# The first feed-forward call of a macaron block, driven by one planned order of work

### What is the reference?

```python
HD, M = (512, 1792)                     # x is (1, 1024, 512) float32, 32 heads of 16

def dequant_nf4(q, absmax, shape):      # blocks of 64
    w = NF4_CODE[q.reshape(-1)]
    w = w.reshape(-1, BLOCK) * absmax[:, None]
    return w.reshape(shape)

def ffn(x):
    g = jnp.einsum('bsh,mh->bsm', x, Wg)      # Wg, Wu: (M, HD), dequantized
    u = jnp.einsum('bsh,mh->bsm', x, Wu)
    return jnp.einsum('bsm,hm->bsh', silu(g) * u, Wd)

x = x + 0.5 * ffn(layernorm(x))
x = x + attention(layernorm(x))               # rope, causal, projections with bias
x = x + 0.5 * ffn(layernorm(x))               # the same weights again
```

### What does the change do?

All engines of the first call follow one list, `FFN_PLAN`. The merges of lines are done in halves of 512 columns, in place in two PSUM banks (6 and 7), by maxima alone (the negative part has its sign turned); ScalarE writes the lines A1 and B1 straight to PSUM and reads the codes as they are, so the clamp of the codes is gone. Down units 0, 1 and 2 are made during gate-and-up units 3, 6 and 9 and spilled; three weight buffers form a ring, and units that are needed again are brought back from DRAM. Unit 0's negative part is merged ahead of the norm statistics, and the normalization of the first call moves from VectorE to ScalarE. The loops of both calls are unrolled on SyncE and TensorE, and in the first call on all engines; some constants are loaded at other times and buffers lie at other addresses. The core of the diff:

```diff
-LINE_ORDER = ["p1011", "p1213", "n23", "n45", "p1415", "n01", "p89"]
-LINE_SLOT = {name: n for n, name in enumerate(LINE_ORDER)}
-LINES = len(LINE_ORDER)
-MERGES = 6
+LINE_OF = {"A1": ("n45", -1.0), "A2": ("n23", -1.0), "A3": ("n01", -1.0),
+           "B1": ("p89", 1.0), "B2": ("p1011", 1.0), "B3": ("p1213", 1.0), "B4": ("p1415", 1.0)}
+LINE_SLOT = {"A2": 0, "A3": 1, "B2": 2, "B3": 3, "B4": 4, "N": 5, "P": 6}
+SLOTS = len(LINE_SLOT)
+MERGES = 12
...
+        first_xn = at("first_xn", 152, [P, ST, E], F32)
...
+        AHEAD = {3: 0, 6: 1, 9: 2}
+        DOWN = [[0, 3, 1, 2, 4, 5, 6], [4, 5, 6, 0, 1, 2, 3]]
+
+        MADE = [0, 1]
+        for m in range(MT):
+            MADE += [m + 2] if m + 2 < MT else [m + 5]
+            if m in AHEAD:
+                MADE.append(MT + AHEAD[m])
+        MADE += [UNITS - 2, UNITS - 1]
...
+        FFN_PLAN = lines_of(0, ("A1", "A2", "A3", "B2", "B3", "B1", "B4")) + lines_of(1, ("A2", "A3", "B2"))
+        FFN_PLAN += [("neg", 0), ("stats", 0), ("rstd", 0), ("pos", 0), ("sum", 0), ("stats", 1), ("rstd", 1)]
+        FFN_PLAN += [("xn", 0), ("xn", 1), ("xturn", 0), ("xsplit", 0)]
+        for st in range(1, HT):
+            FFN_PLAN += ([("xn", st + 1)] if st + 1 < HT else []) + [("xturn", st), ("xsplit", st)]
+        FFN_PLAN += lines_of(1, ("A1",)) + [("turn", 0), ("split", 0), ("gate", 0, 0, 0), ("neg", 1)]
+        FFN_PLAN += [("xn", st) for st in range(HT, ST)] + lines_of(1, ("B3", "B4"))
+        for st in range(HT, ST):
+            FFN_PLAN += [("xturn", st), ("xsplit", st)] + (lines_of(1, ("B1",)) if st == HT + 1 else [])
+        FFN_PLAN += [("gate", 0, 0, 1), ("pos", 1), ("sum", 1)] + lines_of(2, ("A2", "A3", "A1"))
+        for m in range(MT):
+            nx = MADE.index(m + 2 if m + 2 < MT else m + 5)
+            made_last = [MT + p for slot, p in AHEAD.items() if slot == m - 2]
+            for unit in made_last:
+                FFN_PLAN += [("turn", MADE.index(unit)), ("split", MADE.index(unit))]
+            if m > 0:
+                FFN_PLAN += [("gate", m, 0, 0), ("gate", m, 0, 1)]
+            if m == MT - 1:
+                FFN_PLAN += [("hs", 0), ("hs", 1)]
+            FFN_PLAN += [("neg", nx)] + lines_of(nx, ("B2", "B1", "B3", "B4")) + [("pos", nx), ("sum", nx)]
+            FFN_PLAN += [("silu", m, 0), ("hid", m, 0)]
+            turned_next = MADE.index(m + 1 if m + 1 < MT else MT + 3)
+            if m == 0:
+                FFN_PLAN += [("gate", m, 1, 0), ("gate", m, 1, 1)]
+            FFN_PLAN += [("turn", turned_next), ("split", turned_next)]
+            if m > 0:
+                FFN_PLAN += [("gate", m, 1, 0), ("gate", m, 1, 1)]
+            FFN_PLAN += lines_of(nx + 1, ("A2", "A3", "A1")) + [("silu", m, 1)]
+            if m in AHEAD:
+                FFN_PLAN += [("neg", nx + 1)] + lines_of(nx + 1, ("B2", "B1", "B3", "B4")) + [("hid", m, 1), ("pos", nx + 1), ("sum", nx + 1)]
+                FFN_PLAN += lines_of(nx + 2, ("A2", "A3", "A1"))
+            else:
+                FFN_PLAN += [("hid", m, 1)]
+        fresh4, fresh5, fresh6 = UNITS - 3, UNITS - 2, UNITS - 1
+        FFN_PLAN += [("down", 0)] + lines_of(fresh5, ("B2", "B1", "B3", "B4")) + [("neg", fresh5), ("pos", fresh5), ("hs", 2), ("sum", fresh5)]
+        FFN_PLAN += [("down", 1), ("turn", fresh4), ("split", fresh4)] + lines_of(fresh6, ("A2", "A3", "A1", "B2", "B1"))
+        FFN_PLAN += [("hs", 3)] + lines_of(fresh6, ("B3", "B4")) + [("neg", fresh6), ("pos", fresh6), ("sum", fresh6)]
+        FFN_PLAN += [("down", 2), ("turn", fresh5), ("split", fresh5), ("hs", 4), ("down", 3), ("turn", fresh6), ("split", fresh6), ("hs", 5)]
+        FFN_PLAN += [("down", 4), ("angles", 0), ("hs", 6), ("down", 5), ("down", 6)]
...
+            load_codes(0)
+            sp.dma_start(ident[:, :], identity).then_inc(first_loaded, 16)
             sp.dma_start(xres[:, 0:HT, :], x_dram[:, 0:HT, :]).then_inc(x_loaded[0], 16)
+            load_codes(1)
             sp.dma_start(xres[:, HT:ST, :], x_dram[:, HT:ST, :]).then_inc(x_loaded[1], 16)
-            sp.dma_start(ident[:, :], identity).then_inc(first_loaded, 16)
             sp.dma_start(absmax_gu[:, 0], gate_absmax.rearrange("(t p b) -> p t b", p=P, t=MT)).then_inc(first_loaded, 16)
             sp.dma_start(absmax_gu[:, 1], up_absmax.rearrange("(t p b) -> p t b", p=P, t=MT)).then_inc(first_loaded, 16)
-            load_gate_up(1, 1, 1)
+            load_codes(2)
...
+            def line(n, name):
+
+                known, sign = LINE_OF[name]
+                a, b = NF4_LINES[known]
+                if name == "A2":
+                    act.wait_ge(t_ready, n + 1)
+                if name == "A1" and n == 0:
+                    act.wait_ge(t_ready, 1)
+                if name in ("A1", "B1"):
+                    for side in range(2):
+                        before = MERGES * n + (11 - MERGES if name == "A1" else 5) + side
+                        if before > 0:
+                            act.wait_ge(merged, before)
+                        act.activation(ps[:, 6 + side, :], t_code[:, n % 2, side * BANK:(side + 1) * BANK], ACT.Copy,
+                                       bias=sign * b, scale=sign * a).then_inc(lines_ready, 1)
+                    return
+                if n > 0:
+                    act.wait_ge(merged, MERGES * (n - 1) + {"A2": 2, "A3": 6, "B2": 8, "B3": 10, "B4": 12}[name])
+                act.activation(lines[:, LINE_SLOT[name], :], t_code[:, n % 2, :], ACT.Copy, bias=sign * b, scale=sign * a
+                               ).then_inc(lines_ready, 1)
+
...
+                if kind == "xn":
+                    st = at_item[0]
+                    if st % HT == 0:
+                        act.wait_ge(rstd_ready, st // HT + 1)
+                    act.activation(first_xn[:, st, :], xres[:, st, :], ACT.Identity, bias=shift[:, 1, st:st + 1],
+                                   scale=rstd[:, st:st + 1]).then_inc(xn_ready, 1)
...
-            def clamp_codes(s, u):
-                dve.wait_ge(t_ready, s + 1)
-                dve.tensor_scalar(t_neg[:, u, :], t_code[:, u, :], 0.0, None, ALU.min).then_inc(t_neg_ready, 1)
...
-            def merge_first(s):
-                dve.wait_ge(lines_ready, LINES * s + 2)
-                dve.tensor_tensor(slot("p1213"), slot("p1011"), slot("p1213"), ALU.max).then_inc(merged, 1)
-                dve.wait_ge(lines_ready, LINES * s + 4)
-                dve.tensor_tensor(slot("n45"), slot("n23"), slot("n45"), ALU.min).then_inc(merged, 1)
-
-            def merge_last(s, u):
-                dve.wait_ge(lines_ready, LINES * s + 5)
-                own(s, 1)
-                dve.tensor_tensor(slot("p1415"), slot("p1213"), slot("p1415"), ALU.max).then_inc(merged, 1)
-                dve.wait_ge(lines_ready, LINES * s + 6)
-                own(s, 2)
-                dve.tensor_tensor(slot("n45"), slot("n01"), slot("n45"), ALU.min).then_inc(merged, 1)
-                own(s, 4)
-                dve.scalar_tensor_tensor(slot("n01"), t_neg[:, u, :], NF4_SLOPE_67, slot("n45"), ALU.mult, ALU.min
-                                         ).then_inc(merged, 1)
-                dve.wait_ge(lines_ready, LINES * s + 7)
-                own(s, 3)
-                dve.scalar_tensor_tensor(slot("p89"), slot("p1415"), 0.0, slot("p89"), ALU.max, ALU.max
-                                         ).then_inc(merged, 1)
-
...
+            def merge_negative(n):
+
+                for side in range(2):
+                    dve.wait_ge(lines_ready, line_count(n, ("A1", side), ("A2", None)))
+                    dve.scalar_tensor_tensor(ps[:, 6 + side, :], ps[:, 6 + side, :], 0.0, slot("A2", side), ALU.max, ALU.max
+                                             ).then_inc(merged, 1)
+                for side in range(2):
+                    own(n, 1 + side)
+                    dve.scalar_tensor_tensor(ps[:, 6 + side, :], t_code[:, n % 2, side * BANK:(side + 1) * BANK], -NF4_SLOPE_67,
+                                             ps[:, 6 + side, :], ALU.mult, ALU.max).then_inc(merged, 1)
+                dve.wait_ge(lines_ready, line_count(n, ("A3", None)))
+                if n > 0:
+                    dve.wait_ge(summed, n)
+                for side in range(2):
+                    own(n, 3 + side)
+                    dve.tensor_tensor(slot("N", side), ps[:, 6 + side, :], slot("A3", side), ALU.max).then_inc(merged, 1)
+
+            def merge_positive(n):
+
+                for side in range(2):
+                    dve.wait_ge(lines_ready, line_count(n, ("B1", side), ("B2", None)))
+                    dve.scalar_tensor_tensor(ps[:, 6 + side, :], ps[:, 6 + side, :], 0.0, slot("B2", side), ALU.max, ALU.max
+                                             ).then_inc(merged, 1)
+                dve.wait_ge(lines_ready, line_count(n, ("B3", None)))
+                for side in range(2):
+                    own(n, 7 + side)
```

(227 more changed lines are left out.)

273 lines of the change are left out of this document (87 added, 186 removed).

### What did one profiled run look like?

One profiled execution on the slowest core, in us unless ns is written; L12 is line 12 of the kernel. 1 busy time (PEld: TensorE's weight loads), 2 busy tenths in 40 slices (PEclk: granted clock), 3 DMA queues, 4 the chain that ended last, 5 costly groups with the idle time before them and its releaser, 6 DMA issues.

```text
span 1003.2 us, 13587 instructions
## 1 busy us (share of the span) xinstructions
PE 878.3 (88%) x4938; PEld 638.6 (64%) x4938; DVE 636.5 (63%) x841; ACT 436.4 (43%) x548; POOL 292.3 (29%) x293
## 2 busy tenths in 40 slices
PE   1649999996678989986899999999898999999997
PEld 1437777775466868754455455554377888888885
DVE  6888999999993668765688888888055111112131
ACT  4548666666561413221466666666822011011120
POOL 5445545456663026640042333212200000000000
PEclk9979999998788999985799999999989999999999
DMA  6213333333224824339242355220020232233555
GB/s 161 90 64 126 125 125 125 125 125 105 89 100 178 310 83 160 107 114 118 56 63 31 38 66 66 40 28 2 2 84 1 95 115 84 86 123 105 190 196 181
DMA packets 38529, 102.38 MB, mean 102 GB/s; under 512 B 12479, under 2 KB 16447, under 8 KB 31295
## 3 DMA queue, kind: packets, MB, share of 16 engines
q1 hardware_dynamic: 38476, 101.69, 35.9%
HBM read 68.63 MB, written 32.65 MB: 101 GB/s over the span
## 4 chain that ended last, share of the span: by engine, by line
PE 57%; DVE 20%; issue 9%; ACT 7%; DMA 4%; POOL 1%; SPq 1%; DVEq 1%; ACTq 0%; POOLq 0%
PE ps L1414 6%; PE ps L1344 6%; PE ps L1200 6%; PE ps L1202 5%; PE ps L1201 5%; PE ps L1217 4%; PE ps L1219 4%; PE ps L1218 4%; ACT lines L660 4%; PE ps L1399 4%; DVE lines L884 3%; DVE maxima L1043 3%; DVE lines L868 2%; DVE t_neg L860 2%; DMA stack_q<-max_rows 2%
## 5 line engine op out<-in xcount | busy, mean ns | idle before, releaser
L1043 DVE TENSOR_REDUCE maxima<-ps 128x1 f32<-128x512 f32 (+3 forms) x320 | 186.2, 631 | 54.1 <-PE ps L1350 36.0
L1200 PE MATMUL ps<-xT_hi,wT 128*128 128x512 f32 x448 | 178.8, 399 | 25.6 <-DVE hid L897 19.8
L805 ACT ACTIVATE probs<-ps 128x1024 f32<-128x1024 f32 (+1 forms) x192 | 148.8, 810 | 107.5 <-PE ps L1399 105.5
L1202 PE MATMUL ps<-xT_lo,wT 128*128 128x512 f32 x448 | 175.6, 392 | 0.0
L1201 PE MATMUL ps<-xT_hi,wT 128*128 128x512 f32 x448 | 175.5, 392 | 0.0
L1344 PE MATMUL ps<-stack_k,stack_q 48*128 48x512 f32 (+3 forms) x384 | 125.7, 411 | 3.1 <-DVE maxima L1043 1.0
L897 DVE TENSOR_TENSOR hid<-silu_g,ps 128x512 f32 (+1 forms) x56 | 38.2, 682 | 126.6 <-PE ps L1202 126.6
L1200 PEld LDWEIGHTS ps<-xT_hi,wT 128*128 128x128 f32 x448 | 84.6, 189 | 51.2 <-DVE hid L897 14.2
L1217 PE MATMUL ps<-wT,hs 128*128 128x512 f32 x224 | 93.3, 417 | 25.9 <-POOL hs L365 16.4
L638 POOL TENSOR_SCALAR_AFFINE_SELECT probs<-probs 128x256 f32<-128x256 f32 x128 | 52.2, 408 | 213.1 <-ACT probs L805 210.2
L1399 PE MATMUL ps<-stack_q,stack_k 50*128 50x512 f32 (+3 forms) x384 | 98.3, 416 | 10.6 <-DMA stack_q<-max_rows 9.2
(11 more groups left out here) (108 smaller groups left out, 1413.2 us busy)
## 6 DMA issues: line engine op xcount, KB each, us to landing
wT<-weights_split SPq DMA_DIRECT2D x35, 1024.0 KB, 4.8
weights_split<-wT SPq DMA_DIRECT2D x21, 1024.0 KB, 4.9
stack_q<-qk_rows SPq DMA_DIRECT2D x42, 128.0 KB
stack_k<-qk_rows SPq DMA_DIRECT2D x42, 128.0 KB
qk_rows<-qk_hi SPq DMA_DIRECT2D x16, 256.0 KB, 2.0
qk_rows<-qk_lo SPq DMA_DIRECT2D x16, 256.0 KB, 2.0
codes<-in_L_ffn_gate_q SPq DMA_DIRECT2D x14, 256.0 KB, 4.5
codes<-in_L_ffn_up_q SPq DMA_DIRECT2D x14, 256.0 KB, 4.7
```

The lines of the kernel that those rows point to most:

```text
L805: act.activation(probs[step % 3][pair][:, :, c:HALF], ps[:, 2 * pair:2 * pair + 2, c:HALF], ACT.Exp, scale=float(D) ** -0.5).then_inc(exp_ ...
L1043: dve.tensor_reduce(maxima[:, c // BANK, st, heads[0]:heads[-1] + 1:2], ps[:, side_bank(item), 0:len(heads) * width].rearrange("p (j n) -> ...
L1200: pe.matmul(bank, w[0], xT_hi[:, kt, cols], start=kt == 0, stop=False)
L1202: ins = pe.matmul(bank, w[0], xT_lo[:, kt, cols], start=False, stop=kt == KT - 1)
```

### What were the times without the change?

| what | value |
|---|---|
| time, median of 3 runs (lowest to highest) | 1013.63 us (1008.28 to 1029.43) |
| the profiled execution's own time | 1004.95 us |
| its span in the profile | 1003.2 us |
| PE busy | 878.3 us (88%) |
| DVE busy | 636.5 us (63%) |
| ACT busy | 436.4 us (43%) |
| POOL busy | 292.3 us (29%) |
| mean granted clock of TensorE | 0.95 |

### What did the forecast say?

VectorE was taken to bound the first call, with TensorE leading after the change. Gains of 18 + 6 + 26 = 50 us, less 6 for pipeline start and bank hand-overs, led to 970 us, between 948 and 992.

### What happened to the run time?

Faster: a run takes 3.5% less time than it did.

| | before | after |
|---|---|---|
| time, median (lowest to highest), 4 runs each | 1015.77 us (1008.28 to 1029.43) | 972.82 us (970.87 to 983.83) |
| span of the profiled execution | 1003.2 us | 972.8 us |
| PE busy | 878.3 us (88%) | 874.9 us (90%) |
| DVE busy | 636.5 us (63%) | 565.4 us (58%) |
| ACT busy | 436.4 us (43%) | 446.3 us (46%) |

The ratio after to before is 0.9646, with a 95% interval of 0.9587 to 0.9706; disturbed runs are left out of it, so it is nearer to one than the ratio of the medians.

A forecast was written before the change was run, and what follows sets the result against it.

The forecast's parts named there:

- VectorE set the pace, and a half merge in PSUM costs 0.674 us: First call: VectorE bounds it; twelve 512-column PSUM merges at 0.674 us, split and two products take about 10.7 us a unit.
- TensorE takes the lead at 11.8 us a unit: Gate and up stage: 48 matmuls and eight transposes at 0.226 us take about 11.8 us; 14 units about 166 us.
- Three early down units cost a third less than their 9.3 us each: Gate and up stage: each adds 9.3 us of VectorE, about a third hidden by TensorE's slack; about 186 us, not 204.
- takes off 6 us in all: First call: 6 us deducted from the 50 us gain for pipeline start and hand-overs in shared banks 6 and 7.
- The stage starts 6 us earlier: Gate and up stage: should start about 6 us earlier because unit 0 is merged while x is awaited.
- Both down halves take 90 us in place of 116: Down halves, bounded by TensorE: 336 matmuls take 76 us; with transposes and waits 90 us instead of 116.
- Attention and the second call stay as they are: After the first call: attention and the second call were expected to be unchanged.
- The forecast of slower: First call: half merges waiting for ScalarE's line cost 1.2 us, a unit 17 us; about 1060 us in all; chance 0.05.

### Why was the prediction right in its total, and where it was not?

The time fell as forecast: 972.82 us against 970, inside 948 to 992. **The main cause is that VectorE's merges left SBUF.** With the merges put in PSUM alone, in the old order, with two weight buffers and no early units, the kernel took 974.9 us, 0.957 of before; with all the rest of the change but the merges in SBUF it took 1019.8 us, 1.004 of before.

- *VectorE set the pace, and a half merge in PSUM costs 0.674 us.* Right. Groups of half merges took 0.680 to 0.693 us on average in PSUM; in SBUF the two groups that run beside GpSimd took 1.379 and 0.925 us on average and the others 0.683 to 0.717 us. What the forecast did not name is the reason. It set the half merge against 2.92 us for a full merge in SBUF, but that was the slowest of six groups while down units were made (1.21 to 2.92 us), and the shortest full merges took no longer than two halves. The runs show what stretches them: pairs of SBUF merges took 1.28 us while GpSimd was idle and up to 4.54 us beside it. The Trainium skill, page "SBUF — State Buffer", section "Who interferes with whom", says that a VectorE instruction with two SBUF inputs contends with a GpSimd instruction that reads SBUF, and one with at most one SBUF input, outside the 2-port modes, does not. By that rule the twelve merges, with one input in PSUM each, are free of it, and the traces agree (692 ns against 1379 ns for the same first merge).
- *TensorE takes the lead at 11.8 us a unit.* Right: 11.7 us between products in the steps with one unit, 12.9 us before.
- *Three early down units cost a third less than their 9.3 us each, and the gate and up stage shrinks from 204 to 186 us (its terms give 184).* Wrong, and this is the step that failed: the stage took 205.5 us, no less than before. An early unit cost all of 9.2 us (7.0 in its step, 2.2 in the next), so the three cost 27.6 us in place of 18.6. None of it was hidden, although VectorE was idle for 6.4 of the 44.2 us in which three gate and up units and one early unit are made: in the early unit's step it merges two units ahead of the next split, and TensorE stands 5.86 us for that split and then works at a granted clock of 0.83 for 11.9 us. Whether another order would hide part of it was not tested. The other term mis-sized is the beginning: from the first split to the first product it took 21 us (29.9 to 50.8 us), where the sum counts one unit's 11.8 us and takes off 6 us in all.
- *The stage starts 6 us earlier, since unit 0 is merged while x is awaited.* It started 11.4 us earlier, but not for that reason: with the statistics put first again the split ended at 30.0 us in place of 29.9. What the traces of before and after show in its place is a normalization pair of VectorE that took 6.5 us before and has moved to ScalarE, and a first unit that is transposed after four tiles of x instead of eight; no run took these apart.
- *Both down halves take 90 us in place of 116.* Right in size: 91.1 us. But TensorE was busy for only 43.4 of the 51.2 us of the first half, with one wait of 7.8 us for GpSimd, and three of its units had been paid for in the stage before. Without early units the first call ended 4.7 us earlier, at 321.8 us, and the kernel took 970.64 us.
- *Attention and the second call stay as they are.* They took 646.3 us against 641.4 us in the profiled executions. So of the 35.3 us gained in the first call 30.4 us reached the end of the profile. The same stretch took 654.8 us with the old order and merges in PSUM, though its code is that of before: the executions differ there by themselves, and this is no cost that the change can be shown to have.

The forecast of slower, with ScalarE and VectorE handing one pair of banks to and fro at 1.2 us a half merge, did not come: in the gate and up stage VectorE waited at most 0.8 us at a time for a line of ScalarE, and its half merges took 0.69 us.

The total was met partly by luck. The forecast's terms give 50 us less 6, so 44 us; in the two profiles the first call gained 35.3 us, since the start was 5 us better than forecast, the gate and up stage 19 us worse and the down halves 1 us worse. The 43 us between the medians are more than these 35.3 us; the ratio of 0.9646 stands for about 36 us.

### What carries over to other kernels?

When VectorE bounds a stage and one of its groups has very different times in different stretches, look at what GpSimd does beside it before reordering anything: an accumulator in PSUM, with one SBUF input, kept its 0.69 us throughout. Making work early pays only if the order lets slack take it up; here the three units moved forward cost 24.3 us in the stage that made them and saved 20 us in the stage they came from, and the plan built around them was worth nothing that the merges alone had not brought (972.82 and 974.9 us). Test each part of a bundle alone: two runs, the one part alone and all but that part, settled the cause.

### What did the runs show of the hardware?

GpSimd gains too: its scaling of gate and up units took 2608 ns before and 1904 ns after, its shift of the codes 1541 and 1046 ns. With the merges put in PSUM alone these took 1904 and 1048 ns. In the changed plan with the merges in SBUF they took 1998 and 1278 ns, so the place of the merges does not explain all of it; order and length of the merges differ there too. And a half merge that reads and writes PSUM costs no more than an undisturbed one in SBUF (692 against 686 ns).

At the start of attention TensorE is granted its lower clock for a while, and for how long differs between the two profiled executions, though the code of attention is the same. Windows of before and of after, 20 us each, 10 and 14 us after the first exponential (470.1 and 436.4 us):

```profile
480.00:500.00 20.00, 17.33 (x131) 9.02 (x128) 12.78 (x24) 10.45 (x14) 1.63 (x4) 0.82 0.16 49
```

```profile
450.00:470.00 20.00, 19.55 (x100) 9.90 (x99) 10.32 (x19) 8.43 (x11) 0.81 (x2) 0.50 0.02 6
```

At 0.50, the level of 1.2 GHz, 100 matmuls were started in 20 us and not 131 (the two windows do not hold quite the same work). In both kernels the clock fell while TensorE was at work (before: busy 4.33 of 5 us at 1.00 up to 455 us, then 4.79 of 5 us at 0.64; after: 4.63 of 5 us at 1.00 up to 420 us, then 4.61 of 5 us at 0.72). Only at 0.50 did TensorE stand nearly or wholly idle (4 matmuls from 465 to 470 us before, none from 430 to 435 us after). The clock was back at 0.97 from 480 to 485 us before, and still at 0.50 from 465 to 470 us after. Over the six profiled executions the stretch behind the first call took 641.4 to 654.8 us, so differences of a few microseconds between two profiles are read from the end of the first call here, not from the span.
